# A looped image and text block on one core: raw pixel load placed behind the y round trip, a prologue split by patch parity, and the branch on the weight flag one iteration later

**Profile.** The page is one execution under the profiler, slowest core; times in us unless marked ns, Lnnn a source line. Parts: engine busy times, 40 slices in busy tenths (PEclk is TensorE's granted clock), DMA queues, the critical chain, the costliest instruction groups (busy, mean ns, idle before and its releaser), DMA issues.

```text
span 1426.3 us, 25870 instructions
## 1 busy us (share of the span) xinstructions
PE 1224.9 (86%) x7137; PEld 662.5 (46%) x7137; DVE 1085.5 (76%) x2412; ACT 1001.3 (70%) x1955; POOL 434.4 (30%) x437
## 2 busy tenths in 40 slices
PE   2658898989898989898989889899999999998976
PEld 2434445445454444454545445454444444434434
DVE  4549787778787878787778777877888888887833
ACT  2437686767777677768685858586888787787732
POOL 7404042424242423333232333331311321321220
PEclk8769899999999999999899989999999999999987
DMA  6230414140404050505040414130323222322210
GB/s 183 56 75 28 104 31 112 28 115 26 116 26 115 17 123 6 132 6 126 16 120 22 116 26 104 38 81 23 92 67 94 78 77 76 80 77 58 75 36 15
DMA packets 154671, 99.60 MB, mean 70 GB/s; under 512 B 129057, under 2 KB 143265, under 8 KB 153281
## 3 DMA queue, kind: packets, MB, share of 16 engines
q1 hardware_dynamic: 151120, 97.58, 26.9%
q10 hardware_dynamic: 3504, 1.46, 0.5%
HBM read 58.39 MB, written 40.60 MB: 69 GB/s over the span
## 4 chain that ended last, share of the span: by engine, by line
PE 36%; issue 22%; DMA 10%; ACT 9%; POOL 9%; DVE 8%; SPq 5%; POOLq 0%; DVEq 0%; ACTq 0%
PE Y L1228 6%; PE U L1218 6%; DMA y_scr<-y_fx 6%; PE P L1385 5%; PE P L1288 5%; PE P L1386 5%; DVE U L771 3%; PE P L1321 3%; DMA yT<-y_scr 3%; ACT h L976 3%; ACT rawn L987 2%; SPq L651 2%; DVE act L891 1%; POOL yT L1121 1%; POOL zT L1125 1%
## 5 line engine op out<-in xcount | busy, mean ns | idle before, releaser
L771 DVE TENSOR_TENSOR U<-h,a_col 128x512 f32<-128x512 f32 x1096 | 704.5, 689 | 147.7 <-ACT h L976 146.7
L976 ACT ACTIVATE h<-U 128x512 f32<-128x512 f32 x1096 | 608.1, 603 | 240.8 <-PE U L1218 239.1
L1218 PE MATMUL U<-x_diag,b_st 128*128 128x512 f16 x1096 | 370.2, 388 | 63.0 <-DVE U L771 45.1
L1228 PE MATMUL Y<-h,read_st 128*32 128x512 f32 x2192 | 271.0, 613 | 0.7 <-ACT h L976 0.7
L1218 PEld LDWEIGHTS U<-x_diag,b_st 128*128 128x128 f16 x1096 | 105.1, 100 | 220.8 <-DVE U L771 146.0
L1160 POOL TENSOR_TENSOR xT_act<-act,xT_act 128x448 f16<-128x448 f32 x114 | 117.5, 1040 | 195.1 <-ACT xT_act L1060 194.1
L1288 PE MATMUL P<-tok_w,xT_act 128*112 128x256 f32 x672 | 169.7, 391 | 2.3 <-ACT xT_act L993 2.3
L1288 PEld LDWEIGHTS P<-tok_w,xT_act 128*112 128x112 f32 x672 | 120.2, 182 | 54.0 <-issue 21.2
L1400 PE MATMUL P<-down_w,xT_act 128*112 128x256 bf16 x480 | 118.5, 282 | 6.9 <-POOL xT_act L1160 4.6
L1228 PEld LDWEIGHTS Y<-h,read_st 128*32 128x32 f32 x2192 | 58.2, 111 | 138.4 <-issue 114.9
L1401 PE MATMUL P<-down_w,xT_act 128*112 128x256 bf16 x480 | 117.4, 279 | 0.0
(11 more groups left out here) (152 smaller groups left out, 1517.3 us busy)
## 6 DMA issues: line engine op xcount, KB each, us to landing
raw<-in_x SPq DMA_DIRECT2D x42, 448.0 KB, 6.1
gate_scr<-gate_o SPq DMA_DIRECT2D x20, 448.0 KB, 2.5
gate_in<-gate_scr SPq DMA_DIRECT2D x20, 448.0 KB, 7.7
tok_scr<-tok SPq DMA_DIRECT2D x19, 448.0 KB, 3.3
res<-tok_scr SPq DMA_DIRECT2D x19, 448.0 KB, 3.7
out<-res SPq DMA_DIRECT2D x76, 112.0 KB, 2.3
x_diag<-scan_scr SPq DMA_DIRECT2D x312, 16.0 KB
x_diag<-scan_scr SPq DMA_DIRECT2D x304, 12.0 KB
```

The costliest lines, as they stand in the source:

```text
L771: dve.tensor_tensor(U[bank_of(slot)][:, :].rearrange("p (l b) -> p l b", b=B), h[:, (slot - CHUNKS) % RING, :].rearrange("p (l b) -> p l b ...
L976: sc.activation(h[:, slot % RING, :], U[bank_of(slot)][:, :], ACT.Tanh, scale=1.0 / U_SCALE).then_inc(squashed, 1)
L1218: pe.matmul(U[bank_of(slot)][:, :], b_st[:, c, :], x_diag[:, c, :, t * B:t * B + B], start=False, stop=True, skip_group_check=True).then_i ...
L1228: mm = pe.matmul(Y[c4 * 32:c4 * 32 + 32, :], read_st[:, t, half, :], h[:, (t * CHUNKS + half * RG + c4) % RING, :], start=(t == 0 and half ...
```

**Starting point.**

| quantity | value |
|---|---|
| time, median of 3 | 1426.93 us (1425.58 to 1428.28) |
| profiled execution, its own time | 1428.12 us |
| its span | 1426.3 us |
| TensorE busy | 1224.9 us (86%) |
| VectorE busy | 1085.5 us (76%) |
| ScalarE busy | 1001.3 us (70%) |
| GpSimd busy | 434.4 us (30%) |
| mean DMA rate | 70 GB/s |
| chain that ended last | PE 36%, issue 22%, DMA 10%, ACT 9%, POOL 9%, DVE 8%, SPq 5% |

**Computes.**

```python
y = _layernorm(p, ln1_g, ln1_b)            # p: patches, 768 pixels each
y = jnp.einsum('bnf,fe->bne', y, W) + bias
y = _layernorm(y, ln2_g, ln2_b)
h = jnp.concatenate([y, txt], axis=1)      # 32 x 273 x 256
# recurrent block, on every second token of _layernorm(h)
x_sub = x_sub * rsqrt(mean(x_sub ** 2) + EPS) * g_norm
x_proj, gate = split(einsum('bld,ed->ble', x_sub, w_in) + b_in, 2)
def step(h, xt):
    h = jnp.tanh(h * A + xt[:, :, None] * Bm)
    return h, h @ c_sum + Dv * xt
out = repeat(einsum(ys * silu(gate), w_out) + b_out, 2)
h = h + out
# feed-forward block, integer weights times 1/127
h = h + (silu(n @ wg.T) * (n @ wu.T)) @ wd.T     # n = _layernorm(h)
```

**Patch.** In `sync_body` the load of the next raw pixels no longer stands at the head of an iteration but behind the two loads of yT; for iteration 0 it moves into the setup, ahead of the feed-forward weights. In the prologue the patches are turned and embedded by parity (first the four turns of even patches, then the four of odd ones), VectorE takes over three of ScalarE's normalisations, half of the copies and the token normalisation of pair 0, and only that pair is waited for where it was all before. The setup's own instructions get slots in the tables. The casts, maxima and flag of the feed-forward weights move from "first" to "second"; TensorE reads the flag and branches after iteration 1, where it did so after iteration 0, and the order of the two branches is swapped. All tables get new slot numbers; of those only "image" is shown with its old numbers.

```diff
...
     "image": dict(
-        shrink=(1, 1, 3, 3, 4, 4, 6, 7), turn=(7, 7, 8, 10, 12, 12, 12, 14), attend=(15, 16), average=(19, 21),
-        embed=(17, 19, 19, 20, 20, 21, 24, 25, 25, 27, 28, 28), turn_fx=(32, 32), ffn_gate=(34, 37, 40, 42, 45, 49),
-        ffn_up=(34, 39, 42, 43, 50, 52), turn_xa=(35,), project=(40, 40, 46, 48), finish=(6, 9), raw_patch=(11, 11,
-        11, 15, 15, 15, 15, 15, 15, 15, 15, 16, 17, 18), raw_means=(21,), raw_deviation=(23,), raw_variance=(24,),
-        res_stats=(21,), res_variance=(21,), res_shift=(25,), fx_low_part=(34, 34), tok_stats=(28, 32),
-        tok_shift=(29, 40), ln_stats=(35,), ln_shift=(35,), raw_shift=(32,), x_low_part=(43,), ffn_product=(36, 40,
-        44, 47, 51, 55), y_copy=(0,), xT_copy=(7, 7, 11, 11, 12, 12, 12, 14), fx_apply=(25, 26, 27, 28),
-        fxT_copy=(31, 31), tok_normalise=(27, 39), ln_apply=(34,), xaT_copy=(35,), x_copy=(39,), gate_silu=(47,),
-        ffn_silu=(32, 36, 39, 42, 45, 50), act_high_part=(41, 42, 43, 48, 49, 53), normalise=(47, 51, 54, 55, 55,
-        55, 55), residual=(21,)),
+        shrink=(2, 3, 3, 3, 5, 7, 7, 7), turn=(7, 9, 10, 12, 13, 14, 15, 15), attend=(17, 18), average=(20, 22),
+        embed=(19, 19, 19, 20, 20, 21, 24, 25, 26, 29, 29, 29), turn_fx=(30, 30), ffn_gate=(34, 37, 39, 45, 46, 48),
+        ffn_up=(34, 37, 44, 45, 49, 53), turn_xa=(36,), project=(39, 41, 46, 46), finish=(8, 10), raw_patch=(18, 18,
+        18, 18, 18, 18, 19, 19, 20, 22, 22, 22, 22, 22), raw_means=(23,), raw_deviation=(24,), raw_variance=(25,),
+        res_stats=(25,), res_variance=(26,), res_shift=(28,), fx_low_part=(34, 34), tok_stats=(29, 33),
+        tok_shift=(31, 35), ln_stats=(35,), ln_shift=(36,), raw_shift=(48,), x_low_part=(45,), ffn_product=(36, 40,
+        45, 46, 51, 55), y_copy=(0,), xT_copy=(7, 7, 9, 12, 13, 13, 14, 18), fx_apply=(26, 26, 26, 26),
+        fxT_copy=(30, 30), tok_normalise=(29, 33), ln_apply=(34,), xaT_copy=(36,), x_copy=(41,), gate_silu=(46,),
+        ffn_silu=(34, 37, 42, 43, 45, 51), act_high_part=(40, 41, 43, 46, 48, 54), normalise=(55, 55, 55, 55, 55,
+        55, 55), residual=(23,)),
...
     "first": dict(
...
+        turn=(1, 1, 1, 1, 1, 2, 3, 7), embed=(1, 1, 1, 1, 3, 7, 8, 9, 9, 12, 12, 17), weight_turn=(0, 0, 2, 4),
+        weight_copy=(5, 15, 22, 26), xT_copy=(15, 17, 17, 20), first_copy=(0, 0, 0, 4), tok_stats=(14, 44),
+        tok_centre=(19, 19), tok_affine=(23, 24), tok_shift=(44,), tok_normalise=(38,), ln_stats=(33,),
+        ln_shift=(36,), ln_apply=(24,), ln_apply_first=(38,), turn_xa=(20,), xaT_copy=(36,), project=(22, 38, 55,
+        55), x_copy=(42,), x_low_part=(51,), gate_silu=(48,), raw_patch=(18, 24, 24, 24, 25, 25, 27, 27, 30, 35, 37,
+        42, 44, 45), raw_means=(47,), average=(45, 51), raw_deviation=(50,), raw_variance=(50,), raw_shift=(55,),
+        normalise=(43, 44, 44, 44, 44, 44, 47), clear_banks=(29,), sum_c=(16,), read_scale=(54,), b_split=(0, 0, 3,
+        4, 10, 11), c_pair=(29,), clear_stage=(47,), diag_half=(46,)),
...
     "second": dict(
...
+        turn=(0, 0, 1, 1, 2, 3, 4, 4), average=(19, 20), embed=(4, 5, 7, 8, 13, 13, 22, 22, 23, 28, 31, 33),
...
+        55), ffn_odd=(42, 46, 54, 55, 55), ffn_cast=(0, 0, 0, 0, 0), ffn_max=(5, 21, 28, 30, 30, 37),
+        count_large=(37,), flag_large=(39,), bias_split=(0, 0, 0, 0, 0, 0, 0, 0, 0)),
...
             load_raw(sp, 0)
...
             sp.dma_start(c_r, Cm.rearrange("(p two) s -> p (two s)", two=2)).then_inc(s_bc, 16)
-            sp.wait_ge(raw_in, CH * 16)
+            sp.dma_start(rows[:, 3, :], b_out.rearrange("(a d) -> a d", a=1).to_broadcast([PT, D])).then_inc(s_rows, 16)
+            sp.wait_ge(s_wts, 48)
             sp.sem_inc(passed, 1)
+            sp.wait_ge(norm_even, STEPS)
+            sp.sem_inc(passed, 1)
+            sp.wait_ge(norm_odd, STEPS)
+            sp.sem_inc(passed, 1)
+            load_raw(sp, 1)
             for where, w, k0, n in ffn_r:
                 sp.dma_start(where.bitcast(INT32).rearrange("p (k d) -> p k d", k=n),
                              w.rearrange("(k p) d -> p k d", p=128)[:, k0:k0 + n, :]).then_inc(s_int, 16)
 
...
+        def setup_scalar(sc):
+            sc.dma_start(cst[:, 0:C_READ], consts[:, 0:C_READ]).then_inc(s_cst, 16)
+            sc.dma_start(b1, ln1_b.rearrange("(h k c) -> k h c", h=2, c=CH)).then_inc(s_gb, 16)
+            sc.dma_start(g1, ln1_g.rearrange("(h k c) -> k h c", h=2, c=CH)).then_inc(s_gb, 16)
+            sc.wait_ge(s_half, 1)
+            sc.activation(fsg[:, 0, 0:1], half_th[:, :], ACT.Silu).then_inc(passed, 1)
+            sc.wait_ge(raw_in, CH * 16)
             sc.dma_start(w_in_r, w_in.rearrange("(k p) d -> p k d", p=128)).then_inc(s_wts, 16)
+            sc.dma_start(a_r, A.rearrange("(p two) s -> p (two s)", two=2)).then_inc(s_wts, 16)
             sc.dma_start(w_out_r, w_out.rearrange("(k p) d -> p k d", p=128)).then_inc(s_wts, 16)
...
             gp.wait_ge(s_half, 1)
-            gpsimd_body(gp, -1, **AHEAD)
-            gp.wait_ge(s_rows, 64)
-            gp.sem_inc(passed, 1)
-            gp.wait_ge(s_cols, 48)
-            gp.sem_inc(passed, 1)
...
         def count_large(pe):
 
             pe.wait_ge(s_max, len(ffn_r) + 3)
-            pe.wait_ge(s_sum, 1)
-            pe.matmul(Y[0:1, 0:1], large[:, 6:7], large[:, 7:8], start=True, stop=True).then_inc(s_large, 1)
+            pe.wait_ge(tok_small, 26)
...
             r, g, s, q, d = i + 1, i, i - 1, i - 2, i - 3
-            if ahead:
-                sp.wait_ge(norm_even, r * STEPS)
-                sp.sem_inc(passed, 1)
-                sp.wait_ge(norm_odd, r * STEPS)
-                sp.sem_inc(passed, 1)
-                load_raw(sp, r)
             if post:
...
                                  y_scr[:, :, :, d2, :].rearrange("c l t n -> (c l) t n")).then_inc(y_ld, 16)
+            if ahead and due(i):
+                sp.wait_ge(norm_even, r * STEPS)
+                sp.sem_inc(passed, 1)
+                sp.wait_ge(norm_odd, r * STEPS)
+                sp.sem_inc(passed, 1)
+                load_raw(sp, r)
...
+            def normalise_part(t):
+                dve.wait_ge(raw_small, 6)
+                w = 2 * t
+                dve.tensor_scalar(rawn[:, w, :].rearrange("p (y x) -> p y x", x=PATCH), raw[:, :, w, :],
+                                  raw_s[:, 5, w:w + 1], raw_s[:, 6, w:w + 1], ALU.mult, ALU.add).then_inc(norm_first, 1)
+
+            def first_copy(n):
+                hf, par, t0, nt = turn_part(n)
+                dve.wait_ge(turned_ps, n + 1)
+                dve.tensor_copy(
+                    xT[:, hf * CH:hf * CH + CH, par, :].rearrange("p c (b t) -> p t c b", t=STEPS)[:, t0:t0 + nt],
+                    P[turn_bank(n)][:, 0:nt * RAWP].rearrange("p (t c b) -> p t c b", c=CH, b=B)).then_inc(first_dve, 1)
+
+            def tok_centre(k):
+                dve.wait_ge(s_rows, 64)
+                dve.wait_ge(tok_small, 6)
+                dve.scalar_tensor_tensor(tok[:, k, :], tok[:, k, :], tok_mv[:, k, 0:1], rows[:, 1, :],
+                                         ALU.subtract, ALU.mult).then_inc(tok_norm, 1)
+
+            def tok_affine(k):
+                dve.wait_ge(tok_rstd, 1)
+                dve.wait_ge(tok_norm, k + 1)
+                dve.scalar_tensor_tensor(tok[:, k, :], tok[:, k, :], tok_s[:, 1, k:k + 1], rows[:, 2, :],
+                                         ALU.mult, ALU.add).then_inc((tok_g, tok_done)[k], 1)
+                if k == 1:
+                    dve.sem_inc(tok_small, 1)
+
+            def ln_apply_first():
+                dve.wait_ge(ln_small, 6)
+                dve.tensor_scalar(xa[:, 0, :], tok[:, 0, :], ln_s[:, 1, 0:1], ln_s[:, 2, 0:1], ALU.mult, ALU.add)\
+                    .then_inc(xa_done, 1)
...
+                if t == 4 and not due(r):
+                    sc.wait_ge(norm_even, 4)
+                    sc.wait_ge(norm_first, 3)
+                    sc.sem_inc(norm_even, 3)
+                    return
...
+                    ACT.Copy).then_inc(xT_done if due(g) else first_act, 1)
+                if n == 6 and not due(g):
+                    sc.wait_ge(first_act, 4)
+                    sc.wait_ge(first_dve, 4)
+                    sc.sem_inc(xT_done, 8)
...
         def turn_part(n):
 
-            hf, par, late = n // 4, (n // 2) % 2, n % 2
+            par, hf, late = n // 4, (n // 2) % 2, n % 2
             return hf, par, 4 * late, 3 if late else 4
...
+        def tok_bank(pair, g):
+            return U[2] if pair == 0 and not due(g) else P[1 - pair]
...
             def embed(k, f0):
 
-                if f0 == 0 and k == 0:
+                if f0 == 0 and k == 0 and due(g):
                     pe.wait_ge(xT_done, (g + 1) * 8)
-                    if not due(g):
-                        pe.wait_ge(s_tokw, 1)
+                if not due(g) and f0 == 0 and k % 2 == 0:
+                    pe.wait_ge(s_tokw, KF)
+                    pe.wait_ge(first_act, 2 + k)
```

(194 more changed lines are left out.)

170 lines of the change are left out of this document (81 added, 89 removed).

**Predicted.** The prediction took a serial prologue chain to the first scan slot and TensorE, the busiest engine, waiting for y in image iterations as bounds. Its sum: 1426.9 - 16 + 4 - 24 = 1391 us, range 1367 to 1413 us.

**Outcome.** Run time went down by 3.0%.

| | before | after |
|---|---|---|
| time, median | 1427.61 us (1425.58 to 1430.98, 4 runs) | 1384.93 us (1382.85 to 1387.51, 4 runs) |
| ratio, 95% interval | | 0.970 (0.9671 to 0.973) |
| span of the profiled execution | 1426.3 us | 1381.1 us |
| mean granted clock of TensorE | 0.943 | 0.977 |

The change takes 42.7 us, about 3%. The page of the kernel after has the same number of matmuls (7137) in less TensorE busy time (1198.4 us, against 1224.9 us before). The PEclk line gives TensorE's granted clock in tenths of full speed, in 40 equal slices of the span.

A forecast was written before the change was run, and what follows sets the result against it.

The forecast's parts named there:

- The y round trip shortens by 5.3 us, which removes the 2.9 us wait.: Image iterations: with the raw load behind the store of y, 5.3 us off the round trip; TensorE's 2.9 us idling goes.
- 24 us from 11 iterations, 2.9 us each, with a discount on 32 for bunched statistics and normalisations.: Image iterations: idle time gone, 32 us over some 11; counted as 24, as raw statistics and normalisation bunch late.
- The prologue gives 16 us: x_lo, the last piece of the scan's first input, at 57 us, the first scan matmul at 68 us.: Prologue: parity split brings x_lo 9 us sooner; first scan matmul follows diagonal loads, about 11 us behind x_lo; 16 us gained.
- VectorE's next statistics were to wait for a raw load that starts at 35 us: Prologue: VectorE's next statistics sit inside the chain to x_lo and wait for the raw load, starting at about 35 us.
- The branch's wait goes because the branch is moved; it and the weight maxima may cost 4 us later.: First scan matmul no longer waits behind the flag; branch between iterations 1 and 2 and weight maxima may return 4 us.
- the forecast's way to a slower end: Bunched work stalls each of 11 image iterations 2 us more than the round trip gives: about 1437 us; slower: 0.04.

**Why the prediction was right in its sum, and which step failed.**

The main cause of the measured gain is the raw load's new place: it lets y through first, so that in the image iterations TensorE no longer idles 2.9 us ahead of the attention product and no longer runs at its lower clock behind it. Of the 45.2 us between the two profiled executions, ten image iterations give 35.3 us, and the prologue with the first iteration 15.4 us; the end loses 4.5 us. With the raw load alone put back at the head, all new slots kept, the kernel took 1423.5 us, 1.0009 of the kernel before, and the iterations took 73.2 us again in place of 69.7. That run kept the prologue's 16 us and lost them elsewhere: 4.9 us in the stretch behind the prologue, 4.9 us at the end, and 5.3 us because the new slots, with the load at the head, are slower than the old ones. The new slots are needed too: with the raw load alone moved, on the old slots, the kernel took 1489.5 us (1.0449), since VectorE reached the raw statistics 7.9 us ahead of the pixels. Neither half explains the gain without the other. The gate's load of 448 KB, which SyncE had issued between the raw load and y, went 7 us ahead of y with the same edit; what that gives apart from the raw load was not tested.

Point by point:

- **The y round trip shortens by 5.3 us, which removes the 2.9 us wait.** Right. The store of y fell from 7.16 to 1.82 us, GpSimd's wait for it from 16.1 to 8.3 us, TensorE's wait to nothing. The prediction laid the 7.16 us to the raw load alone; three raw loads and the gate's load, of 448 KB each, stood ahead of the store.
- **24 us from 11 iterations, 2.9 us each, with a discount on 32 for bunched statistics and normalisations.** Too small, and wrongly made up: it was 35.3 us, 3.5 in each of ten iterations. In the first of the eleven TensorE had not waited for y, and nothing was gained (68.77 us before, 68.98 after). The term was mis-sized because it priced a wait by its idle time. In the iteration of the kernel before that was put into short windows, the granted clock was at its lower level for about 5 us behind the wait (0.50 for 2.9 us, then 0.66 for 3 us; 1.2 GHz in place of 2.4). Over the ten iterations TensorE's busy time fell from 65.0 to 62.7 us in each, for the same 383 matmuls, and its idle time only from 8.2 to 7.0 us: some 2.3 us of the 3.5 are the clock, 1.2 us idle time. With the old slots and only the attention product later, iterations at the full clock had 62.9 us of busy time, so it is the clock that makes the difference. That 24 us came within a third of 35.3 us is thus partly luck: the idle time alone gave 12.5 us. What the bunched work costs in the changed kernel was not tested; with the raw load at the head the new slots cost 0.6 us in an iteration.
- The Trainium skill, TensorE: Matmul & The Clock Gate, section What's actually happening, describes an idle array as falling to 1.2 GHz and warming up again under sustained work. The trace agrees (0.50 behind a wait of 2.9 us, 1.00 some 6 us on).
- **The prologue gives 16 us: x_lo, the last piece of the scan's first input, at 57 us, the first scan matmul at 68 us.** They came at 55.7 and 65.9 us, the matmul 18.6 us sooner than before: 9.3 us by x_lo's earlier time, and 9.3 us because the wait behind the flag no longer follows it. From the first scan matmul to ScalarE's first copy of y out of PSUM, at the end of iteration 1, the changed kernel took 3.3 us longer (71.9 against 68.6 us), so 15.4 us were left. One link was wrong: VectorE's next statistics were to wait for a raw load that starts at 35 us. The load started at 27.4 us, and the statistics, from 37.6 us on, did not wait for it. The split by parity was not tested apart from the rest of the prologue.
- **The branch's wait goes because the branch is moved; it and the weight maxima may cost 4 us later.** This is the step that failed, though its number nearly held. With the branch moved alone the first scan matmul came 8.7 us sooner and the first copy of y not at all; TensorE idled 4.1 and 4.0 us at the new place instead. What removes the cost is the order of the two branches, which the prediction left out: with only that swapped, the first copy of y came 9.2 us sooner and the kernel took 0.9966 of the time (0.9942 to 0.999). In the changed kernel TensorE waits 0.5 us for a diagonal load at that place, so the 3.3 us lost in iteration 1 are not the branch's; whether they are the weight maxima's was not tested.
- The Trainium skill, Runtime: NRT & Kernel Launch, Instruction fetch mechanics, says that a taken branch to code outside the fetched window has to wait for that code. The traces agree: from 74 to 86 us there were two packets on the instruction queue, and TensorE idled 13 us, with the branch that is run standing second; with it first there were none of those packets, and 4.8 us of idling.
- **The end** wasn't in the sum. The last scan group and the tail, with new tables, lost 4.5 us (87.0 to 91.5 us). The loss stayed with the raw load alone put back (91.9 us), and with the image table put back as well (91.7 us), so it isn't the loop's; which of the new tables brings it was not tested.

The errors point both ways, and in part cancel: 11.3 us too little for the image iterations and 3.4 us too little for the prologue's net (12 against 15.4), against 4.5 us missed at the end and 1.0 us in the other stretches. That makes 45.2 us between the profiled executions in place of 36; between the medians it was 42.7 us. Hence 1391 us forecast and 1384.9 measured. That seven normalisations in the last slot would stall the scan, the forecast's way to a slower end, did not come about: each of the ten image iterations from copy 2 to copy 12 became shorter.

**What to carry to other kernels.**

A bulk load that isn't urgent should stand behind the short transfers that something waits for, but its readers' slots must move with it: undone alone in the changed kernel, the move took all of the 3% back, and done alone on the old slots it cost 4.5%. Look at what else the queue holds behind such a load; here it was the gate's load. Price a wait of TensorE with what its clock does behind it, from windows of the trace. When a run-time branch stands between two long bodies, put the body that runs first, and read the idle time at the next milestone too: a wait that leaves one place may stand in the next.

**What the runs showed of the hardware.**

- A conditional jump of TensorE over a long unused body cost 8 to 9 us: 12.99 us idle at one place (9.5 us behind the flag), 4.1 and 4.0 us at another. With the bodies swapped the idle time at the first place was 4.8 us, ended by VectorE.
- A wait of TensorE of 2.7 to 2.9 us was followed, in the two cases put into short windows, by a granted clock of 0.50 to 0.66 for 4 to 6 us. The clock also fell, to 0.52, behind 4 us in which TensorE was busy for 2.11 us and waited no longer than 1.4 us at once. Iterations with nearly the same wait (2.9 and 3.1 us) still differed: 72.3 us at a mean clock of 0.98 and 74.5 us at 0.93 in one execution. Executions of the kernel before on one chip went along with this, from 1418.0 us at a mean clock of 0.951 to 1427.4 us at 0.943.
- Four 56 KB stores of y took 7.16 us behind four loads of 448 KB, issued up to 3.8 us ahead on the same queue, and 1.8 to 1.9 us without them.
